# Layer norms through aggregated moments, scaling and combining on GpSimd, and reordered beginnings of two attentions

### What is the reference?

```python
x = x + xattn0(layernorm(x), ctx)   # 16 heads of 8, one shared k/v head, keys within 32 tokens
x = x + ffn0(layernorm(x))          # own layernorm with gamma, beta; ternary weights;
                                    # a shared expert and 1 of 8 routed experts (256 wide), times its probability
x = x + xattn1(layernorm(x), ctx)   # 16 heads of 8, all 128 keys, biases
x = x + ffn1(layernorm(x))          # activations to int8 levels, ternary w1 (128->512),
                                    # depthwise conv of 3 taps over tokens, silu, levels again, ternary w2

def act_quant(x):
    scale = 127.0 / clip(max(abs(x), axis=-1, keepdims=True), 1e-05)
    return clip(round(x * scale), -128, 127) / scale
```

### What was edited?

The variance comes from VectorE's aggregating instruction (bn_aggr) on the statistics, and GpSimd's part shrinks from ten small operations to two. From the third group of each attention on, GpSimd normalises, and in the second attention also weighs and adds the expert outputs, instead of VectorE. In the first attention the bulk of x, the small weights, the expert weights and the filling of the sorted buffer are loaded later (steps 4, 7, 11 on), and the ternary weights are made in steps 27 to 37. In the second attention four gathers instead of eight precede the first norm, the slot of the first group is cleared by VectorE ahead of the steps, the others at steps 1 (by ScalarE) and 4. The q rows of the first batch are copied on their own. In the last block the second scales are made for two batches at a time instead of four, WHOLE_LAG is 8, and the last store is of one batch.

```diff
-SMALL_STEP, SUM_STEP, TERNARY_STEP, FFN_STEP = 7, 8, 22, 3
+REST_STEP, FFN_STEP, SMALL_STEP, SUM_STEP, TERNARY_STEP = 4, 7, 9, 13, 27
@@ norm
 def norm_stats(nc, dve, f, g, rows):
-    dve.wait_ge(f.moment, g.count(f.moments))
     for b in range(GB):
-        last = nc.vector.bn_stats(f.bn[:, b, :], rows(b))
+        last = v.bn_stats(f.bn[:, b, :], rows(b))
     last.then_inc(f.stats, 1)
-def norm_rstd(nc, m, pl, f, g):
...
+    dve.wait_ge(f.stats, g + 1)
+    dve.wait_ge(f.normed, g)
+    for b in range(GB):
+        last = v.bn_aggr(f.mv[:, b, :], f.bn[:, b, :])
+    last.then_inc(f.moment, 1)
+
+def norm_root(nc, m, pl, f, g):
+    gp = nc.gpsimd
+    pl.wait_ge(f.moment, 3 * g + 1)
+    gp.tensor_tensor(out=f.wide[:, :], in0=f.mv[:, :, 1], in1=m.eps[:, :], op=ALU.add).then_inc(f.moment, 1)
+    pl.wait_ge(f.moment, 3 * g + 2)
+    gp.tensor_tensor(out=f.rs[:, :], in0=f.wide[:, :], in1=m.minus_half[:, :], op=ALU.pow).then_inc(f.moment, 1)
+
+def norm_apply(engine, queue, f, g, rows, out):
+    queue.wait_ge(f.moment, 3 * g + 3)
     for b in range(GB):
-        last = nc.vector.tensor_scalar(out(b), rows(b), f.mean[:, b:b + 1], f.rs[:, b:b + 1], ALU.subtract, ALU.mult)
+        last = engine.tensor_scalar(out(b), rows(b), f.mv[:, b, 0:1], f.rs[:, b:b + 1], ALU.subtract, ALU.mult)
     last.then_inc(f.normed, 1)
@@ attention
-    FILL = range(8, 8 + 2 * (NQ // 2), 2)
+    FILL = range(11, 11 + 2 * (NQ // 2), 2)
@@ sync
                 if layer == 0 and step == 0:
-                    for g in range(1, NG):
+                    sp.dma_start(m.x[:, GB:2 * GB, :], a["x"][GB:2 * GB].rearrange("b p d -> p b d")).then_inc(p.x_second, 16)
+                if layer == 0 and step == REST_STEP:
+                    for g in range(2, NG):
...
-                    for term in range(TERMS):
-                        sp.dma_start(qs[i][DH * term:DH * term + DH, :, :], (hi, hi, lo, lo)[term][:, 0, :]).then_inc(q_in[i], 16)
+                    for part, landed in ((slice(0, S), q_first), (slice(S, GT), q_in[i])) if g == FIRST else ((slice(0, GT), q_in[i]),):
+                        for term in range(TERMS):
+                            sp.dma_start(qs[i][DH * term:DH * term + DH, :, part], (hi, hi, lo, lo)[term][:, 0, part]).then_inc(landed, 16)
@@ gpsimd
+            def combine(g):
+                gp, own = nc.gpsimd, back[g % 2]
+                pl.wait_ge(gathered_in[g % 2], 16 * GB * (g // 2 + 1))
+                for b in range(GB):
+                    last = gp.tensor_scalar(own[:, b, :], own[:, b, :], m.prob[:, GB * g + b:GB * g + b + 1], None, ALU.mult)
+                last.then_inc(weighed, 1)
+                pl.wait_ge(weighed, g - 1)
+                xg = m.x[:, GB * g:GB * g + GB, :]
+                gp.tensor_tensor(out=xg, in0=xg, in1=own[:, :, :], op=ALU.add).then_inc(combined, 1)
...
-                for b in range(2 * GB):
+                for b in range(GB):
                     gather(b)
             for step in range(STEPS):
-                g = group_at(step, 0)
+                g = group_at(step, STATS)
                 if g is not None:
-                    norm_rstd(nc, m, pl, norm, At(0, g, NG, NG))
+                    norm_root(nc, m, pl, norm, g)
+                    if g > FIRST + 1:
+                        if g >= 1:
+                            pl.wait_ge(turned_x, g)
+                        norm_apply(nc.gpsimd, pl, norm, g, rows(g), lambda b: xn[:, b, :])
+                if layer == 1 and step == 0:
+                    for b in range(GB, 2 * GB):
+                        gather(b)
...
+                g = group_at(step, -1)
+                if layer == 1 and g is not None and g > FIRST + 1:
+                    combine(g - NG)
@@ scalar
             if layer == 1:
-                copy(ks[0][:, :, :].rearrange("p h (b s) -> p (h b) s", b=GB),
-                     m.plain_k[:, :].unsqueeze(1).to_broadcast([P, H * GB, S])).then_inc(cleared[0], 1)
...
+                if layer == 1 and step == 1:
+                    copy(ks[0][:, :, :].rearrange("p h (b s) -> p (h b) s", b=GB),
+                         m.plain_k[:, :].unsqueeze(1).to_broadcast([P, H * GB, S])).then_inc(cleared[0], 1)
@@ vector
+            else:
+                clear(FIRST % SLOTS)
             for step in range(STEPS):
+                if step == Q_PROJ + 1:
+                    lower(FIRST, 0, q_hi, q_lo)
                 row_max(qm, 0)
...
                     if layer == 1:
-                        combine(g - NG)
+                        if g <= FIRST + 1:
+                            combine(g - NG)
+                        dve.wait_ge(combined, g - NG + 1)
...
-                if g is not None:
-                    norm_apply(nc, dve, norm, At(0, g, NG, NG), rows(g), lambda b: xn[:, b, :])
+                if g is not None and g <= FIRST + 1:
+                    if g >= 1:
+                        dve.wait_ge(turned_x, g)
+                    norm_apply(v, dve, norm, g, rows(g), lambda b: xn[:, b, :])
...
                 if layer == 1 and step == 1:
+                    mark_ones()
+                if layer == 1 and step == 4:
                     clear(1)
-                    mark_ones()
-                if layer == 1 and step == 3:
-                    clear(2)
@@ class ConvTail
-    UP_LAG, WHOLE_LAG = 5, 10
+    UP_LAG, WHOLE_LAG = 5, 8
+    PAIR = 2
...
-            if t % GB == GB - 1:
+            if at == self.PAIR - 1:
                 last.then_inc(self.levelled, 1)
-                self.scale(dve, self.amax2[g % 3], g, 1, self.levelled, 4)
+                self.scale(dve, self.amax2[h % 3], h, 1, self.levelled, 4)
```

More of the change, by code:

```diff
@@ L136, in __init__ @@
         self.pool_made, self.scaled0, self.late_made = sem("pool_constants"), sem("first_weights_scaled"), sem("late_constants")
-        self.x_first, self.first_in, self.small_in = sem("x_first"), sem("first_weights_loaded"), sem("small_weights_loaded")
+        self.x_first, self.x_second = sem("x_first"), sem("x_second")
+        self.first_in, self.small_in = sem("first_weights_loaded"), sem("small_weights_loaded")
         self.ffn_in, self.conv_in = sem("ffn_weights_loaded"), sem("conv_rows_loaded")
@@ L140, in __init__ @@
         self.rescaled, self.ternary = sem("weights_rescaled"), sem("ternary_ready")
-BANDS_MADE, IDENTITY_MADE, NORM_MADE = 12, 14, 18
-SMALL_STEP, SUM_STEP, TERNARY_STEP, FFN_STEP = 7, 8, 22, 3
+BANDS_MADE, IDENTITY_MADE, NORM_MADE = 12, 14, 16
+REST_STEP, FFN_STEP, SMALL_STEP, SUM_STEP, TERNARY_STEP = 4, 7, 9, 13, 27
 SCALE_STEP = SUM_STEP + CHUNKS
@@ L171, in first_constants @@
     assert step.n == IDENTITY_MADE
-    for t, value in ((m.minus_half, -0.5), (m.quarter, D / 4), (m.per_d, 1.0 / D), (m.eps, EPS)):
+    for t, value in ((m.minus_half, -0.5), (m.eps, EPS)):
         step.then(g.memset(t[:, :], value))
@@ L266, with __init__ @@
 class Norm:
-    def __init__(self, nc, st, sem, n, twice=False, sems=None):
-        self.twice, self.moments = twice, 14 if twice else 9
+    def __init__(self, nc, st, sem, n, sems=None):
         self.bn = st.enter_context(nc.sbuf_tensor(n + "bn", [P, GB, 6], F32))
-        self.mean, self.rs, self.apart, self.pooled = (st.enter_context(nc.sbuf_tensor(n + x, [P, GB], F32))
-                                                       for x in ("mean", "rs", "apart", "pooled"))
+        self.mv = st.enter_context(nc.sbuf_tensor(n + "mv", [P, GB, 2], F32))
+        self.wide, self.rs = (st.enter_context(nc.sbuf_tensor(n + x, [P, GB], F32)) for x in ("wide", "rs"))
@@ L277, in __init__ @@
         self.stats, self.moment, self.normed = sems or (sem(n + x) for x in ("stats", "moment", "normed"))
 def norm_stats(nc, dve, f, g, rows):
-    dve.wait_ge(f.moment, g.count(f.moments))
+    v = nc.vector
     for b in range(GB):
-        last = nc.vector.bn_stats(f.bn[:, b, :], rows(b))
+        last = v.bn_stats(f.bn[:, b, :], rows(b))
     last.then_inc(f.stats, 1)
-def norm_rstd(nc, m, pl, f, g):
-    gp = nc.gpsimd
[L291 to L326, removed]
@@ L356, in __init__ @@
         self.q_in, self.k_in = [sem(f"q_in{i}") for i in range(SLOTS)], [sem(f"k_in{i}") for i in range(SLOTS)]
+        self.q_first, self.weighed = sem("q_first"), sem("y_weighed")
         self.by_query, self.maxed, self.by_key, self.exped = (sem(x) for x in ("by_query", "maxed", "by_key", "exped"))
@@ L370, in attention @@
     STEPS = B + ADD if layer == 0 else CONV_AT + ConvTail.STEPS
-    FILL = range(8, 8 + 2 * (NQ // 2), 2)
+    FILL = range(11, 11 + 2 * (NQ // 2), 2)
     LEAD = 1
+    STATS = 0
+    FIRST = NG * layer
     KG = 2 if layer == 0 else H
@@ L386, in attention @@
     by_key, exped, weighted, wv_kept, gathered = k.by_key, k.exped, k.weighted, k.wv_kept, k.gathered
+    q_first = k.q_first
     recip, o_ready, o_turned, ot_kept, out_proj = k.recip, k.o_ready, k.o_turned, k.ot_kept, k.out_proj
     added, biased, combined, gathered_in, emptied = k.o_added, k.biased, k.combined, k.gathered_in, k.emptied
```

(83 more changed lines are left out.)

7 lines of the change are left out of this document (1 added, 6 removed).

### What does the profiler show before the change?

The page is one execution under the profiler, slowest core; times in us unless marked ns, Lnnn a source line. Parts: engine busy times, 40 slices in busy tenths (PEclk is TensorE's granted clock), DMA queues, the critical chain, the costliest instruction groups (busy, mean ns, idle before and its releaser), DMA issues.

```text
span 709.3 us, 15525 instructions
## 1 busy us (share of the span) xinstructions
PE 548.8 (77%) x5518; PEld 348.7 (49%) x5518; DVE 439.5 (62%) x1173; ACT 402.4 (57%) x857; POOL 302.2 (43%) x522
## 2 busy tenths in 40 slices
PE   3589999989977795576321679888798788899994
PEld 1245555546557442354210457766677554444442
DVE  5477777666462743298370777777878655566642
ACT  1137676757868333477520156655676654677776
POOL 8311125997045277277483332342202222544421
PEclk9999999989975588699655699999999999999996
DMA  6774433202000011512205544443440000000001
GB/s 175 170 214 99 89 50 51 37 6 32 3 2 0 8 54 53 153 31 61 75 26 74 81 65 59 63 63 53 53 60 7 2 3 0 16 15 16 16 16 45
DMA packets 46765, 37.14 MB, mean 52 GB/s; under 512 B 5985, under 2 KB 44129, under 8 KB 46689
## 3 DMA queue, kind: packets, MB, share of 16 engines
q1 hardware_dynamic: 42016, 31.54, 23.5%
q0 software_dynamic: 2048, 4.20, 2.3%
q10 hardware_dynamic: 2624, 0.41, 0.4%
HBM read 13.32 MB, written 9.44 MB: 32 GB/s over the span
## 4 chain that ended last, share of the span: by engine, by line
PE 27%; POOL 12%; DVE 12%; issue 9%; ACT 7%; DMA 4%; DVEq 0%; POOLq 0%; SPq 0%; ACTq 0%
PE bank L1169 7%; POOL h_sorted L1342 4%; DVE a_nmax L649 3%; PE bank L839 3%; PE bank L815 3%; PE bank L798 3%; DVE e_th L1459 2%; DMA a_ks<-a_lo 1%; ACT a_ks L1123 1%; DVE x_res L696 1%; DVE a_xn L333 1%; DMA qs<-a_nmax_t 1%; PE bank L912 1%; PE bank L906 1%; PE bank L1678 1%
## 5 line engine op out<-in xcount | busy, mean ns | idle before, releaser
L649 DVE TENSOR_REDUCE a_nmax<-bank 128x4 f32<-128x384 f32 (+1 forms) x256 | 152.3, 616 | 71.0 <-PE bank L795 36.9
L541 ACT ACTIVATE a_prob<-bank 128x512 f32<-128x512 f32 x256 | 147.9, 599 | 74.0 <-PE bank L815 39.7
L1169 PE MATMUL bank<-qs 128*128 128x512 f32 x192 | 89.3, 601 | 4.1 <-ACT qs L1146 4.1
L839 PE MATMUL bank<-a_prob,a_vs 128*32 128x128 f32 (+1 forms) x1536 | 70.0, 316 | 3.1 <-ACT a_o_t L541 3.1
L298 POOL TENSOR_TENSOR a_mean<-a_bn 128x4 f32<-128x4 f32 x16 | 5.4, 335 | 136.1 <-DVE a_bn L284 135.7
L798 PE MATMUL bank<-a_ks,qs 127*128 127x128 f16 x512 | 46.5, 227 | 19.2 <-DVE a_nmax L649 17.0
L901 PE MATMUL bank<-id,a_xn 128*128 128x128 f32 x64 | 13.4, 347 | 53.1 <-DVE a_xn L333 53.1
L839 PEld LDWEIGHTS bank<-a_prob,a_vs 128*32 128x32 f32 x1536 | 40.3, 110 | 26.3 <-issue 17.4
L1079 DVE SCALAR_TENSOR_TENSOR qs<-a_ks,bank 128x512 f32<-128x512 f32 x32 | 22.0, 686 | 49.5 <-ACT a_ks L1153 49.5
L1169 PEld LDWEIGHTS bank<-qs 128*128 128x128 f32 x192 | 34.0, 190 | 36.5 <-issue 30.9
L798 PEld LDWEIGHTS bank<-a_ks,qs 127*128 127x128 f16 x512 | 33.0, 101 | 29.9 <-DVE a_nmax L649 25.3
(11 more groups left out here) (242 smaller groups left out, 1274.2 us busy)
## 6 DMA issues: line engine op xcount, KB each, us to landing
qs<-a_hi SPq DMA_DIRECT2D x32, 128.0 KB
qs<-a_lo SPq DMA_DIRECT2D x32, 128.0 KB
h_sorted<-a_empty SPq DMA_DIRECT2D x5, 512.0 KB, 8.9
e_h_in<-h_sorted SPq DMA_DIRECT2D x10, 256.0 KB, 5.2
y_sorted<-e_y SPq DMA_DIRECT2D x10, 256.0 KB, 2.3
x_res<-in_x SPq DMA_DIRECT2D x8, 256.0 KB, 5.6
a_ctx_tok<-in_ctx SPq DMA_DIRECT2D x8, 256.0 KB, 8.1
a_ks<-a_hi SPq DMA_DIRECT2D x16, 128.0 KB
```

The costliest lines, as they stand in the source:

```text
L541: return f.activation(out, in_, func, **more)
L649: v.tensor_reduce(nmax[t % 2][:, 4 * u:4 * u + 4], src, AX.X, ALU.max, negate=True).then_inc(maxed, 1)
L839: last = mm.matmul(weighted_out[VM * u:VM * u + VM, S * i:S * i + WIDE], values[:, pv % GB, h if layer == 1 else c, :], probs[:, h:h + WID ...
L1169: mm.matmul(tile, self.xp[g % 2][:, t % GB, tap:tap + S], self.taps[:, tap, :], start=tap == 0, stop=False)
```

### How fast was the old version?

| what | value |
|---|---|
| time, median of 3 runs | 713.65 us (711.92 to 718.09) |
| profiled execution: time / span | 711.08 us / 709.3 us |
| busy: PE, DVE, ACT, POOL | 548.8, 439.5, 402.4, 302.2 us |
| first attention | 0 to about 203 us; from statistics to statistics of a group of four 20.1 us (74.63 to 94.73) |
| expert block | about 203 to 346 us |
| second attention, steady | 21.76 us for a group of four (460.15 to 481.91) |
| last block, steady | 15.14 us for a group of four (619.38 to 634.52) |
| last block, draining | 2.06 us for a step (695.93 to 697.99) |
| granted TensorE clock | 1.00 in 410-550 us, 0.56 in 350-380 us, 0.62 in 380-410 us |

### Faster or slower?

Run time went down by 4.5%.

| | before | after |
|---|---|---|
| time, median | 715.77 us (711.92 to 718.09, 4 runs) | 682.77 us (681.97 to 685.11, 4 runs) |
| profiled execution: time / span | 711.08 / 709.3 us | 682.03 / 680.3 us |
| busy: PE, DVE, ACT, POOL | 548.8, 439.5, 402.4, 302.2 us | 547.7, 431.3, 402.2, 319.6 us |

The ratio is 0.9549, with a 95% interval of 0.9493 to 0.9606: faster by 4.5%. The profiled execution of before lay at the low end of its runs, so the two traces differ by 29.0 us and the medians by 33.0.

What follows compares the result with a forecast made beforehand. Bounds: transfers, clears and norms at the beginnings, VectorE in the steady second attention, GpSimd's norm and draining steps in the last block. Gains of 17, 8, 7, 3, 6 and 4 us made 45 us: 668 us, range 653 to 685.

Steps and rivals of the forecast that it cites:

- the first attention: First attention: 8 us from scores coming earlier at its beginning and 3 us from its steady part, 11 us forecast.
- the second beginning: Start of the second attention: fewer gathers, short root, slot already clear; scores some 17 us earlier.
- The steady second attention: Steady groups of the second attention: 2.2 us leave VectorE in each of six; 1.2 us a group, 7 us net.
- TensorE would take part of it back: Steady second attention: aggregation and TensorE's work, busy 43.5 of 50 us, reduce the 2.2 us to 1.2 a group.
- The feared way to a slower kernel: Second attention: slowed GpSimd sets the period, 8 us more in six groups, near 718 us; slower by over 1%: 0.02.
- The last block: Last block: 6 us from a shorter GpSimd norm in its groups and 4 us from two draining steps fewer.
- The groups: Last block: norm of 3.2 us becomes about 1.25; 1.6 us in each of some four groups, 6 us.
- What lies behind the last norm: Drain of the last block, advancing 2.06 us a step: two draining steps fewer, 4 us.
- The floor: Last block: four steps of 3.3 us on TensorE limit how short a group can get.
- an earlier beginning: Start of the first attention: q no longer queued behind the bulk of x, root 2 us shorter; about 8 us.
- its steady part: Steady first attention, taken as bound by TensorE: 3 us.
- That q no longer stands behind the bulk of x: Start of the first attention: one of two reasons, with the 2 us shorter root, for about 8 us.

### Why was the prediction right in its sum's sign and range and wrong in the first attention?

**The main cause.** The kernel became 33 us faster in the median (682.77 against 715.77 us; 29.0 in the traces) because three things left the path of the second attention and the last block: the late clearing of a slot and four of the eight gathers at the second attention's beginning, normalising and combining on VectorE, and most of the length of GpSimd's norm, together with two draining steps at the end. Its trace gives the second attention's beginning 11.9 us, its steady part 9.3 us and the last block 8.8 us; the first attention gave 0.4, and the expert block took 1.4 more, for which no cause was isolated. Undone one at a time, the beginning cost 8.9 us of span (692.03 us in the median), normalising and combining on VectorE 13.7 us (696.69 us), the last block's pairs and lag 4.9 us (687.81 us), and a root as long as before's 22.4 us (707.08 us, only 0.8% faster than before). These four sum to more than the whole gain, so they are not independent: with normalising on GpSimd the root stands in one chain with it, and a long root takes back part of what the other three give.

The forecast was 668 us, 45 us less than before, with a range up to 685. The measured median is inside by 2.2 us. Two terms were far too large, the first attention (11 us, gave 0.4) and the second beginning (17, gave 11.9); that the time still fell inside owes something to luck.

**The beginning of the second attention** was forecast at 17 us: fewer gathers ahead of the norm, a slot already cleared, a short root. The mechanism is right: the copies of k left at 359.4 instead of 371.3 us. The size was off, 11.9 us. The forecast let the scores follow when the first q rows landed, at about 373 us. They came at 380.4 us, behind the second group's part of the steps: in TensorE's order they follow that group's q projection, which started at 378.5 us. That group's four gathers were issued only after the first root, the last of them at 364.1 us, and landed at 371.5 us, 6.5 us after its issue ended, against 1.6 us for the first four; VectorE waited 4.8 us for them before it could combine. They ran beside the copies of k and q; that these slowed them is likely, but no run separates it.

**The steady second attention** was forecast at 1.2 us a group, 7 us together. It was 1.9 us a group (21.76 to 19.87) and 9.3 us together. VectorE lost 2.2 us of a group from the chain and got 0.38 of aggregation. With both operations back on VectorE a group took 22.15 us. That TensorE would take part of it back was overestimated. The feared way to a slower kernel, GpSimd setting the period, did not occur, though GpSimd needs 0.79 us to normalise a batch where VectorE needs 0.34. It was near: with 1.95 us more in the root the chain ran through GpSimd and a group took 21.2 us, so no more than about 0.6 us of slack was left.

**The last block** was forecast at 10 us and gave 8.8, with its parts sized wrongly in opposite directions. The groups were to give 6 us, 1.6 in each of four; the steady ones gave 0.6 each (15.14 to 14.53 us), 3.4 from the first norm to the last. What lies behind the last norm was to give 4 us and gave 5.4 (46.7 to 41.3 us): two draining steps of 2.06 us are 4.1 of them, as forecast (with the old lag the stretch took 45.4 us). The floor was set at four steps of 3.3 us on TensorE, 13.2 us. A group also has to be turned on TensorE, 0.46 us, and copied by ScalarE, 0.61 us, while TensorE waits; with that and the small rows between them the chain of one group is the measured 14.53 us. With the long root back, a group took 15.17 us, before's 15.14.

**The step that failed is the first attention.** It was forecast at 11 us, 8 from an earlier beginning and 3 from its steady part; it gave 0.4. The first scores did come 7.0 us earlier (24.07 against 31.08 us), but half of the reason given for that was wrong. That q no longer stands behind the bulk of x gives next to nothing: with the bulk of x put back at step 0 the first scores still came at 24.46 us. The shorter root gives about 4 us, twice the forecast's 2, because two norms stand ahead of the first scores: with the long root they came at 28.42 us. Most of what is left the forecast did not have: in both kernels GpSimd makes constants between these two norms and starts the second as soon as they are done, and in the kernel before one memset among them took 3.06 us beside a copy of VectorE, where it took 0.20 in the changed kernel.

```profile
15.80 3.06 POOL L186 MEMSET ones<- 128x128 f16 x1
16.11 2.27 DVE L654 COPY qs<-band_q 128x8192 f16<-128x8192 f16 x1
```

(Timeline of the kernel before; the changed kernel's row is 14.31 0.20 POOL L187.)

Then the head start was lost. In us from the first scores to GpSimd's norm of a group:

| kernel | third group | fourth | fifth |
|---|---|---|---|
| before | 6.4 | 23.6 | 43.6 |
| changed | 12.1 | 33.7 | 55.0 |
| changed, all bulk loads as early as before | 8.7 | 32.7 | 54.5 |
| changed, x early, expert weights at step 10 | 8.5 | 25.0 | 56.5 |
| changed, x early, no expert weights and convolution's rows | 6.8 | 23.1 | 43.1 |

The changed kernel loses 11.4 us here, and most of it to bulk transfers. The first 5.7 are gone by the third norm, at 36.15 us, before the expert weights are issued at 42.65 us. Of these, 2.1 to 2.3 are lost with x early too, wherever the weights stand: only the first batch's q rows come early, and the scores of the second batch waited until 29.4 to 29.7 us for the copies of the rest. The other 3.4 or more are there only with the late x: the statistics waited 2.8 us for its rest, which this kernel loads at step 4. The second 5.7 lie behind the third norm, most of them behind the issue of the expert weights, where TensorE did 0.04 us of work from 46 to 50 us with a DMA share of 1.12. To load x early moves the loss and does not remove it: the weights then delay the copies of k of the second group, which landed at 44.7 us, about when they did in the kernel before. In the kernel before, the same transfer ran from 24 to 44 us and cost little, as TensorE first waited for its first scores and then had the work of the first group to do (12.0 of 13 us busy from 31 to 44 us); a kernel that starts earlier is through with that work earlier and then waits. With the weights issued at 24, at 43 or at 51 us, the first root of the expert block came at 204.1, 204.2 and 206.1 us; in the last one the sums of the weights waited 9.5 us while TensorE did 1.6 us of work in 10. Without the transfer the stretch to the fifth norm took 43.1 us, and the kernel 676.71 us. No run had the sums of the weights later as well, so a better order may exist. Against the kernel before, 4.4 us were lost by the fifth group (79.03 against 74.63 us), and the rest gave 4.8 back: 2.6 of them in one group, whose norm in the kernel before stood behind GpSimd's ternary weights (23.4 us from norm to norm against 20.8). Of the other 2.2 us no cause was isolated. The 3 us forecast for the steady part are therefore not there as such.

The Trainium skill, "DMA: Bandwidth & Descriptors", section "Queues, rings and completion order", says that ScalarE and SyncE each own one row of rings and that a DMA engine consumes a ring's descriptors in order. By that rule copies issued behind the weights (44 tiles of 128x128 float32, almost 3 MB) wait for them, and the trace agrees: issued from 33.7 to 36.7 us, they landed at 44.7 us, in the run with all bulk loads early, with a DMA share of 1.01 to 1.09 in 30 to 40 us.

The granted clock is not what the head start was lost to. In the changed kernel it is 0.50 (1.2 GHz) in 24 to 42 us, where before had 1.00 (2.4 GHz). But with x early and the weights at step 10 it stayed 1.00 until 60 us and the time was no better; there it fell to 0.50 only after TensorE had stood still. And with x early, the third norm came at 33.17 us at a clock of 0.50 and at 33.01 us at 1.00, so in that stretch half the clock cost 0.2 us. Behind the stall it can add to the loss: with all bulk loads early, sixteen matmuls of the weighing took 1.94 us at about half the clock, where they take 1.07 us at the full one. How much that adds to the time was not isolated. Neither was why the clock fell at about 22 us with all bulk loads early and not with the weights at step 10: the two programs do the same until 24 us.

What stays open besides: how much of the steady gain is combining's and how much normalising's, and what the store of a single batch at the end gives. Neither was tried. No run kept the head start and left the transfer out at once, so what the first attention could take then is only an estimate, 192 us from 24.1, 43.1 and the 125.2 us behind the fifth group's norm, or 194 with the 2.3 us that are lost by the third norm even with x early.

### What carries over to other kernels?

A wait at a beginning may be hiding a bulk transfer: before counting the whole wait as gain, ask which transfers run in it and which work will have to cover them when it is gone. Moving elementwise work from a loaded engine to an idle one paid here even at 2.3 times the duration, as long as its whole chain (aggregate, root, normalise, turn) fits between two uses; shorten that chain first: with the long root nearly the whole gain was gone. For the floor of a pipelined loop, take the engine's rows over a whole period with what comes once in it, and not its shortest step times the number of steps.

### What did the runs show of the hardware?

Operations on GpSimd can hold up VectorE for as long as they run: with memsets of 4.79, 1.38 and 0.53 us on GpSimd from 19.39 us on, VectorE's four normalising operations, 1.12 us otherwise, took 7.07 us, and the last of them ended after the last memset. The Trainium skill, "SBUF — State Buffer", section "SBUF: two separate sides", calls the port pair that the two share an exclusive lock for a whole instruction and not a split of bandwidth, where VectorE's instruction is in a mode that uses both ports. By that rule such an instruction waits out a memset that started first, and the trace fits, with 5.95 us more for 6.7 us of memsets; which mode the normalising ran in, no run shows. In the other direction, an indirect gather on GpSimd took 2.74 us instead of 0.95 where VectorE was copying constants into a slot for 2.29 us:

```profile
376.57 2.29 DVE L657 COPY a_ks<-plain_k 128x8192 f16<-128x8192 f16 x1
376.93 2.74 POOL L481 DMA_INDIRECT a_back<-y_sorted,pos  x1 [0.30 <-issue]
```

A memset of 128x128 float16 took 3.06 us instead of 0.20 beside such a copy in the kernel before.

The power in the root takes long for its size: a power of 128x4 elements took 1.05 us on GpSimd and an addition of the same size 0.20 us, while VectorE's aggregation of four batches took 0.38 us.
